# PSUM banks of an attention kernel: pieces that VectorE reads move from the score banks to the max banks, and maxima run one step further ahead

## The diff under test

Five kinds of pieces, all read by VectorE (value projections, turned sums, and three of the neighbouring blocks), take a pair of max banks in the turn of the max chunks, of which they use the first bank, and no longer one of the three score banks. One more step at the start of each layer computes two max chunks, so that every chunk behind it is computed one step earlier than before.

```diff
-MAXES_MORE = ((0, 2, 2, 2, 2), (2, 2))
+MAXES_MORE = ((0, 2, 2, 2, 2, 2), (2, 2, 2))
...
+TAKEN_BY_DVE = ("V", "A", "a_qkv", "c_query", "o_out")
...
                 for what in aux_of(n, k) + beside("PE", n, k):
-                    take_score(what)
+                    (take_max if what[0] in TAKEN_BY_DVE else take_score)(what)
```

## The computation

```python
# _L0_xattn_ref (the second layer's also masks the keys), H = 16, DEPTH = 8
qh = _split_heads(q @ Wq + bq)
kh = _split_heads(k @ Wk + bk)
vh = _split_heads(v @ Wv + bv)
logits = jnp.einsum('bhsd,bhtd->bhst', qh, kh) / jnp.sqrt(DEPTH)
attn = jax.nn.softmax(logits, axis=-1)
out = jnp.einsum('bhst,bhtd->bhsd', attn, vh)
out = out.transpose(0, 2, 1, 3).reshape(out.shape[0], -1, D)
return out @ Wo + bo
```

## Baseline

| what | before |
|---|---|
| time, median of 3 runs | 713.86 us |
| the profiled execution's own time / its span | 715.62 us / 713.8 us |
| TensorE busy | 616.4 us (86%) |
| VectorE busy | 503.0 us (70%) |
| ScalarE busy | 468.8 us (66%) |
| chain that ended last, by engine | TensorE 52%, VectorE 24%, ScalarE 13% |
| reduction of a max chunk (VectorE), 256 of them | 301.1 us, 1218 ns each |
| exponentials of a bank of scores (ScalarE), 512 of them | 276.8 us, 596 ns each |
| copy of a bank of values (VectorE), 32 of them | 21.9 us, 684 ns each |

### One profiled run, no edit

One profiled execution on the slowest core, in us unless ns is written; L12 is line 12 of the kernel. 1 busy time (PEld: TensorE's weight loads), 2 busy tenths in 40 slices (PEclk: granted clock), 3 DMA queues, 4 the chain that ended last, 5 costly groups with the idle time before them and its releaser, 6 DMA issues.

```text
span 713.8 us, 20649 instructions
## 1 busy us (share of the span) xinstructions
PE 616.4 (86%) x8641; PEld 408.1 (57%) x8643; DVE 503.0 (70%) x787; ACT 468.8 (66%) x933; POOL 170.1 (24%) x210
## 2 busy tenths in 40 slices
PE   5988999978989998878688777998998999977997
PEld 3346566646666556555366545665666666644665
DVE  5748788868899824556875688888889999233432
ACT  3756778857788875765764646787887989812221
POOL 3262700510340541603500411132150000000000
PEclk9989999989999999899899998999999999978999
DMA  4646674427406516000000002405415324000000
GB/s 115 186 136 233 194 243 160 120 38 260 141 28 233 182 53 245 1 1 1 1 1 1 0 1 42 150 10 182 134 55 186 111 76 128 3 1 1 0 1 15
DMA packets 33240, 65.49 MB, mean 92 GB/s; under 512 B 11611, under 2 KB 19973, under 8 KB 31733
## 3 DMA queue, kind: packets, MB, share of 16 engines
q1 hardware_dynamic: 33148, 64.18, 28.7%
HBM read 42.18 MB, written 21.25 MB: 89 GB/s over the span
## 4 chain that ended last, share of the span: by engine, by line
PE 52%; DVE 24%; ACT 13%; issue 6%; DMA 1%; POOL 1%; SPq 1%; POOLq 0%; DVEq 0%; ACTq 0%
PE ps L1922 11%; DVE max_part L2241 10%; ACT probs L2104 7%; PE ps L1901 6%; PE ps L1843 4%; PE ps L1821 4%; PE ps L1809 4%; PE ps L905 2%; PE ps L906 2%; PE ps L912 2%; ACT kstack L1027 1%; DVE neg_rest L2254 1%; PE ps L805 1%; DMA k_once<-k_part 1%; PE ps L826 1%
## 5 line engine op out<-in xcount | busy, mean ns | idle before, releaser
L2241 DVE TENSOR_REDUCE max_part<-ps 128x2 f32<-128x1024 f32 x256 | 301.1, 1218 | 45.6 <-PE ps L1843 45.3
L2104 ACT ACTIVATE probs<-ps 128x512 f32<-128x512 f32 x512 | 276.8, 596 | 81.1 <-PE ps L1901 78.0
L1922 PE MATMUL ps<-probs,vones 128*9 128x128 f32 x4096 | 164.8, 278 | 9.3 <-issue 6.8
L1843 PE MATMUL ps<-kstack,q_both 52*128 52x512 bf16 x512 | 156.5, 393 | 10.7 <-DVE max_part L2241 5.6
L1901 PE MATMUL ps<-q_both,kstack 52*128 52x128 bf16 x2048 | 156.8, 221 | 2.1 <-DVE vones L2215 1.3
L1922 PEld LDWEIGHTS ps<-probs,vones 128*9 128x9 f32 x4096 | 88.4, 91 | 58.4 <-ACT probs L2104 27.4
L1901 PEld LDWEIGHTS ps<-q_both,kstack 52*128 52x128 bf16 x2048 | 109.4, 95 | 8.6 <-issue 5.0
L1843 PEld LDWEIGHTS ps<-kstack,q_both 52*128 52x128 bf16 x512 | 46.8, 95 | 69.1 <-issue 43.4
L2366 POOL CAST k_part<-k_rest 128x512 bf16<-128x512 f32 x28 | 17.1, 609 | 206.0 <-ACT k_rest L2083 205.3
L1821 PE MATMUL ps<-wx_v,ctxT 128*128 128x128 f32 x256 | 38.5, 295 | 5.0 <-DVE vones L2215 2.7
L1821 PEld LDWEIGHTS ps<-wx_v,ctxT 128*128 128x128 f32 x256 | 32.2, 197 | 10.2 <-ACT probs L2104 4.8
(11 more groups left out here) (266 smaller groups left out, 843.4 us busy)
## 6 DMA issues: line engine op xcount, KB each, us to landing
kstack<-k_twice SPq DMA_DIRECT2D x124, 128.0 KB, 2.7
k_twice<-k_part SPq DMA_DIRECT2D x16, 512.0 KB, 7.0
k_once<-k_part SPq DMA_DIRECT2D x16, 512.0 KB, 7.5
kstack<-k_once SPq DMA_DIRECT2D x124, 64.0 KB, 2.6
ctx_dram<-ctxT SPq DMA_DIRECT2D x4, 1024.0 KB, 5.3
ctxT<-ctx_dram SPq DMA_DIRECT2D x4, 1024.0 KB, 6.6
ctx_in<-in_ctx SPq DMA_DIRECT2D x3, 1024.0 KB, 5.2
ctx_in<-in_ctx SPq DMA_DIRECT2D x4, 256.0 KB, 3.7
```

Source lines behind the costliest of these rows:

```text
L1843: last = pe.matmul(ps[:, BANK_OF["X", n, m][e], :], q_max[head_rows(e, ROWS), p, n % B, :], kstack[head_rows(e, ROWS), n % 2, p, c * BANK: ...
L1922: last = pe.matmul(ps[32 * i:32 * i + VW, ACC, j * P:(j + 1) * P], vones[:, n % 2, t, 4 * j + i, :], probs[:, s % SLOTS, e, 2 * u + p, :], ...
L2104: act.activation(probs[:, s % SLOTS, e, :, :], ps[:, bank_of(("E", s, e)), :].rearrange("p (t q) -> p t q", t=4), ACT.Exp, scale=HD ** -0. ...
L2241: dve.tensor_reduce(max_part[:, m // CHUNKS % 2, m % CHUNKS, :], ps[:, lo:lo + 2, :], AX.X, ALU.max)\
```

## Measured

Change in run time: +1.3%.

The changed kernel took 721.16 us (median of 4 runs, 716.97 to 723.58), beside 712.23 us for the kernel before: a ratio of 1.013, 95% interval 1.008 to 1.018. It is slower, by about 9 us. Its profiled execution took 720.27 us, with a span of 718.4 us. Ratios and intervals are of the fast runs alone (a run over 1.5% above the fastest of its kernel counts as slow) and medians of all runs, so a ratio can differ from the quotient of two medians.

What follows compares the result with a forecast made beforehand. VectorE and TensorE were taken as nearly full, with only waits on TensorE's queue removable: 13.9 us at most, less about 5 coming back, less a part VectorE absorbs, leaves 6 to 9 of 713.86; 706 us predicted, 8 in 10 between 693 and 717.

Steps and rivals of the forecast that it cites:

- Only waits can go, and a step cannot fall much below one maximum: Attention steps: no arithmetic is removed, VectorE and TensorE are nearly full, and one maximum takes about 1.2 us on VectorE.
- a part that VectorE absorbs: Attention steps: some removed waits only uncover VectorE's own limit; this is subtracted without a size, leaving 6 to 9 us net.
- One more step of lead should remove most of the 8.2 us for the split maxima: TensorE's queue: row transposes wait 8.2 us for the split maxima; computing maxima one step earlier should remove most of it.
- The waits for attention output and copied values go nearly whole: TensorE's queue: waits of 3.0 us for attention output and 2.7 us at the value projection go once pieces leave score banks.
- What comes back is 3 to 5 us over some forty pieces: Max chunks behind moved pieces: the 5.6 us already lost there grows by an estimated 3 to 5 us.
- The one step taken as proof: Step shown in the profile: VectorE ends its reduction at 501.41 us, next chunk's weights load at 502.28 us, so it is free.
- The way in which it could end slower: Nearly all forty pieces stall TensorE 0.6 us each, 24 us against some 10 gained: about 728 us; 0.07 slower by over 2%.

## Looking back

### Why the prediction was wrong

**The cause.** The forecast was 706 us, a gain of 6 to 9 us; measured were 721.16 us, a loss of about 9 us (ratio 1.013). Late in the second layer VectorE sets the pace (48.31 of 50 us busy before), and the change makes it idle there, 0.18 us before and 0.41 us behind each copy of projected values: eight steps take 11.19 us instead of 10.45. With the whole change in the first layer alone they took 10.5 us again, and the kernel 715.24 us (ratio 1.0042). So by the medians about two thirds of the loss stand in the second layer.

Either half of the change is enough for these gaps. The maxima one step further ahead, with all banks as before, took 717.67 us against 712.01 us (ratio 1.0088), and eight steps 11.18 us. There the two pairs of max banks hold two chunks for VectorE, 2.35 us of reductions, and the step in which TensorE also turns the row maxima and projects values keeps the next chunk away for 2.75 us. In the kernel before, VectorE's own short work, the split of the maxima (0.64 us), fell just there and filled the rest; one step more of lead moved it out of that step. Moving row transposes and value pieces one step earlier too, in the last three batches, with the same lead, closed the gaps, gave 10.45 us again and 709.53 us in all (ratio 0.9954). So for the lead the cause is shown.

The bank move without the extra lead took 735.98 us (ratio 1.0392), and its eight steps 11.18 us too, although the split stood where it had stood before. There the value projection waits 0.85 us until VectorE has reduced the chunk in the pair of banks it takes, and the long step grows from 2.75 to 3.48 us. That is read from one trace; no run took this wait away by itself.

**"Only waits can go, and a step cannot fall much below one maximum": right, but not used.** If VectorE is 97% busy in a stretch, only its own idle time is worth anything there. The sum was made of TensorE's waits instead, and took off only up to some 3 us, without working them out, as a part that VectorE absorbs.

**"One more step of lead should remove most of the 8.2 us for the split maxima": it removed the wait, not the time.** The wait is gone from the list with the lead alone, but TensorE's wait for reductions at the max chunks rose from 5.6 to 15.7 us. This step failed: VectorE had been working while TensorE waited, so the time had to come back as another wait. The prediction took the lead as free and named no price for it; alone, it made the kernel 0.9% slower.

**"The waits for attention output and copied values go nearly whole": right, but no gain to be seen.** They went, and TensorE's waits for reductions rose from 5.6 to 32.0 us.

**"What comes back is 3 to 5 us over some forty pieces": undersized.** It was 26.4 us of waits, against 13.9 us removed; with the lead alone, and no piece moved, 10.1 us of waits at the max chunks came back already. The one step taken as proof stood early in the second layer, where VectorE idled 0.43 us before the value copy in the kernel before too, and the wait could not show.

**The way in which it could end slower** was put down to the forty pieces that take the max turn. For the bank move by itself the size came near: without the extra lead the kernel lost 24 us, what the prediction had named for forty stalls. But the waits do not measure the loss: there TensorE waited 29.3 us for reductions (18.2 of them at the value projections), and in the whole change, 15 us faster, 32.0 us. With the lead it did not matter measurably which pieces were moved: without the value pieces 1.0136, with them alone 1.0165, all of them 1.013, and the intervals overlap.

**What stays open.** The whole change in the first layer alone measured 1.0042 (1.0006 to 1.0078), so about a third of the loss comes with it, and where was not isolated. Whether the bank move would gain once the long step is moved along was not tried; the bank move without the lead speaks against it, for there the split stood in the long step and the gaps were there all the same. The stretch between the layers' attention steps, from the last turned sums of the first to the first value copy of the second, took 178.7 us before, 186.7 after and 189.7 with the lead alone. In these three profiles that is the largest difference, more than in the second layer (177.0, 180.6 and 181.1 us); the first layer, up to its last turned sums, was shorter instead (268.6, 263.2 and 259.8 us; a stop of TensorE, told below, is 4.4 us of the 268.6 and 1.6 and 1.4 us of the others). The program between is nearly the same; TensorE's granted clock was lower there (0.83 after against 0.88 in its first 35 us). The runs of the kernel before scatter alike (708.39 us at a mean clock of 0.965, 715.05 us at 0.951), so part of the difference of any two profiles is this; how much the change itself adds there is not shown.

The Trainium skill, "Perfetto Trace Analysis", section "Optimization Strategy", tells the reader to look for gaps on the most contended engine in the stretch of interest, and says that a gap that keeps repeating can mean too few buffers in SBUF or PSUM. The trace agrees with the first part: the 0.18 and 0.41 us around each value copy were most of the 0.74 us lost in eight steps. On the second it goes further: with the banks of the kernel before, the same two pairs left no gap as soon as the split stood in the long step again.

### What to carry to other kernels

Find the engine that paces the stretch, and count only its idle time as gain; a wait of another engine that is removed can come back elsewhere, as the 13.9 us did here. Where an engine lives on a backlog bounded by buffers, its short work that needs no buffer is a reserve: place it where the producer takes a long step, and when one schedule constant moves, move the others that depend on its phase. Before a change is credited or blamed as a whole, run its halves: here each was a loss by itself (ratios 1.0088 and 1.0392), and the two together lost less than the larger.

### What was not expected of the hardware

- TensorE stopped for 4.36 us inside a run of sixteen matmuls, 149 us from the start, with no releaser in the trace, and a 512-column matmul took 0.60 us behind it instead of 0.39 us. The seven other profiled executions have such a stop too, of 0.67 to 2.93 us, which ends between 148.9 and 153.1 us; what it is stays open. The granted clock was 1.00 of full speed in the 5 us before and 0.59 in the 5.5 us behind, so mostly at the lower of the clock's two levels. The Trainium skill, "TensorE: Matmul & The Clock Gate", Part 1, gives an idle and a busy level of 1.2 and 2.4 GHz; the rows here do not contradict it.
- A reduction of 1024 elements from PSUM in each partition took 1218 ns on the mean, and 301.1 us of VectorE in all. The Trainium skill, "VectorE: DVE Perf Modes", in its tier table, lists `tensor_reduce` at the base rate alone, for bf16 and fp32 in SBUF and for PSUM; no run here tried another type.
